# Loading a tile's frames half a tile sooner in SyncE's program

## The diff under test

SyncE's program loads the frames of tile `i+3` after it has stored `res` of tile `i+2`, in the middle of body `i`, in place of loading those of tile `i+2` at the head of body `i`. The prologue loads those of tile 2, and the last load is left out where there is no such tile. The load still waits for the matmuls on the frames before; the other engines' programs are the same.

```diff
@@ prologue
                 store_rk(0)
                 keep_rk(0)
                 store_res(1)
+                load_frames(2)
 
             def body(i, rest, ln, x, k):
-                if ln is not None:
-                    load_frames(ln)
                 if rest is not None:
                     store_rk(rest)
                 if ln is not None:
                     store_res(ln)
+                    if not (isinstance(ln, int) and ln + 1 >= TILES):
+                        load_frames(ln + 1)
                 sp.wait_ge(x_ok, 12 * i + 12)
                 sp.sem_inc(held, 1)
```

## The computation

```python
frames = xp[:, idx]                                  # windows of 256 samples, hop 128
h = einsum('bnl,lk->bnk', frames * w, Wm)            # 64 x 158 frames x 128
# attention over x = layernorm(h): per frame a sequence of 64 steps, 8 heads of 64
_, z  = scan(fw_step, W0, (q, k, v, beta))           # W += (b*(v - W k)) k^T ; z = W q
_, hs = scan(rec_step, (R0, h0), (z, rk, rv, rbeta)) # R += (b*(v - R k)) k^T ; h = z + R softmax(h)
h = h + (x + hs.reshape(...) @ W_out.T)
h = h + ffn(layernorm(h))                            # 2 shared experts, 8 routed with top 2
```

## Baseline

| | |
|---|---|
| measured, median of 3 | 7489.16 us |
| profiled execution, its time / its span | 7484.54 / 7482.3 us |
| busy: PE, DVE, ACT, POOL | 79%, 59%, 61%, 55% |
| granted TensorE clock, mean | 0.897 |
| tiles alone, then tiles beside the recurrence | to about 1000 us, then to about 5040 us |
| frames load, issue to landing, min / median / max | 1.9 / 2.7 / 15.3 us |

### Profiler output for the unedited kernel

The page is one execution under the profiler, slowest core; times in us unless marked ns, Lnnn a source line. Parts: engine busy times, 40 slices in busy tenths (PEclk is TensorE's granted clock), DMA queues, the critical chain, the costliest instruction groups (busy, mean ns, idle before and its releaser), DMA issues. The chain is left out here.

```text
span 7482.3 us, 270118 instructions
## 1 busy us (share of the span) xinstructions
PE 5941.5 (79%) x110960; PEld 5243.8 (70%) x110960; DVE 4379.5 (59%) x8175; ACT 4588.5 (61%) x12584; POOL 4137.8 (55%) x1564
## 2 busy tenths in 40 slices
PE   8898878777688787788777788776578777778999
PEld 6787767666577676677666676666477666668888
DVE  3222267677577776677676676765556666663222
ACT  4444466666576666666666566665677676675444
POOL 0000058888478887488788388886255555551000
PEclk9999989899899988899898898987789888889999
DMA  2222322222322322322221322222200111000000
GB/s 42 50 42 50 86 65 52 59 68 71 99 51 45 98 70 40 105 51 67 68 66 36 113 51 67 59 69 61 95 25 20 39 44 44 10 20 17 20 17 11
DMA packets 778799, 404.41 MB, mean 54 GB/s; under 512 B 687242, under 2 KB 728468, under 8 KB 772116
## 3 DMA queue, kind: packets, MB, share of 16 engines
q1 hardware_dynamic: 777620, 387.35, 21.6%
HBM read 188.07 MB, written 178.19 MB: 49 GB/s over the span
## 5 line engine op out<-in xcount | busy, mean ns | idle before, releaser
L317 DVE TENSOR_REDUCE sums<-prod 128x64 f32<-128x4288 f32 (+31 forms) x640 | 1951.0, 3048 | 891.7 <-issue 614.5
L290 POOL TENSOR_TENSOR prod<-KU,expo 128x3840 f32<-128x3840 f32 x160 | 1154.3, 7214 | 0.0
L290 POOL TENSOR_TENSOR prod<-SA,expo 128x3840 f32<-128x3840 f32 x160 | 1153.2, 7207 | 0.0
L1588 PE MATMUL ffn_dn<-ffn_w,ffn_hid 128*128 128x128 f32 x6400 | 884.1, 297 | 242.9 <-ACT ffn_hid L1632 237.3
L1588 PEld LDWEIGHTS ffn_dn<-ffn_w,ffn_hid 128*128 128x128 f32 x6400 | 862.5, 211 | 290.2 <-ACT ffn_hid L1632 233.3
L1632 ACT ACTIVATE ffn_hid<-ffn_up,ffn_b 128x256 f32<-128x256 f32 x1600 | 661.6, 473 | 589.1 <-PE ffn_up L1577 585.5
L275 POOL TENSOR_TENSOR prod<-KU,expo 128x576 f32<-128x576 f32 (+11 forms) x240 | 708.2, 2965 | 544.5 <-ACT expo L379 544.1
L764 PE MATMUL xps<-X,PQ 64*64 64x64 f32 x20480 | 896.5, 231 | 112.9 <-ACT PQ L1131 83.9
L791 PE MATMUL ring<-PQ 64*64 64x64 f32 x20480 | 901.3, 227 | 96.1 <-ACT kqT L1116 68.1
L764 PEld LDWEIGHTS xps<-X,PQ 64*64 64x64 f32 x20480 | 784.4, 145 | 202.3 <-issue 201.8
L1577 PE MATMUL ffn_up<-ffn_x2T,ffn_w 128*128 128x256 f32 x3200 | 830.9, 404 | 56.5 <-ACT ffn_hid L1632 54.7
(11 more groups left out here) (126 smaller groups left out, 10646.2 us busy)
## 6 DMA issues: line engine op xcount, KB each, us to landing
s_scratch<-level SPq DMA_DIRECT2D x640, 128.0 KB, 2.7
SA<-s_scratch SPq DMA_DIRECT2D x20, 2048.0 KB, 14.4
KU<-s_scratch SPq DMA_DIRECT2D x20, 2048.0 KB, 9.6
rk_scratch<-soft SPq DMA_DIRECT2D x160, 128.0 KB, 2.6
rkrow<-soft SPq DMA_DIRECT2D x80, 256.0 KB, 2.4
u_scratch<-X SPq DMA_DIRECT2D x160, 128.0 KB, 2.7
z_scratch<-zrow SPq DMA_DIRECT2D x160, 128.0 KB, 2.7
h_scratch<-Z SPq DMA_DIRECT2D x80, 256.0 KB, 3.2
```

Of the source, the lines that this page charges most:

```text
L290: pool.tensor_tensor(self.value_columns(g, t, m, D), self.state_of(g, t)[:, m:D, :], self.expo[g][:, m:D].unsqueeze(2).to_broadcast([P, D ...
L317: dve.tensor_reduce(self.sums[g][:, t % 2, :], self.value_columns(g, t, 0, columns(t)).rearrange("p s d -> p d s"), AX_X, ALU.add).then_in ...
L1588: last = pe.matmul(dn[e % 2][:, k * IN:(k + 1) * IN], hid[e % 2][:, f, k * P:(k + 1) * P], w2[:, e, f, :], start=(f == 0), stop=(f == FC - 1))
```

## Forecast, written ahead of the run

The prediction took the stops of all computing engines for late frames at group boundaries as kernel time: 62 us at four boundaries plus perhaps 3 us of small waits, so 7489 less 65 is 7424 us, 8 in 10 between 7402 and 7452.

## Measured

Faster: a run takes 1.2% less time than it did.

The changed kernel takes 7401.69 us (median of 4; 7393.23 to 7415.29) against 7493.22 us for the kernel before, run beside it (median of 4; 7478.4 to 7504.33). The ratio is 0.9884, with a 95% interval of 0.987 to 0.9898: 87 us faster by the ratio on 7493, between 76 and 97. The profiled execution of the changed kernel took 7415.29 us, its span is 7413.1 us, against 7484.54 and 7482.3 us before.

The account below looks back on a forecast made before the run.

Parts of the forecast that it names:

- main term: At four group boundaries, frames issued ahead of the group's loads end a wait of about 15.6 us each, giving 62 us.
- The gain at each of these points (boundaries) was priced by DVE's wait, not by TensorE's: Near 2000 us, TensorE's next causal products need values DVE had ready at 2014, so DVE's 16.79 us counts, not TensorE's 22.33.
- The small waits for frames inside the groups: Away from the boundaries, besides the unavoidable first load, waits for frames are small and mostly hidden, worth perhaps 3 us.
- The second scan (the recurrence) may take the time back within the next tiles: Recurrence sets each group's pace, so the stop returns as waits: about 7489 or 7495 us; within 0.3% 0.05, slower 0.01.
- The moved load adds nothing: Issuing frames half a tile before the boundary adds nothing: same transfer, same bytes, and the buffer is free there.

## Afterwards

### Why the prediction was right in its main term and too small in its second

The prediction was 7424 us, a gain of 65 us, with a range from 7402 to 7452; measured were 7401.69 us in the first rounds, at the lower edge of the range (0.3 us under it as a time; the ratio 0.9884 on the 7489.16 us that the prediction started from gives 7402.3), and 7412.81 us in the second.

**The main cause.** Before, at four points where a finished group of 16 tiles is loaded for the second scan, SyncE issued the next frames behind the group's 22 loads of 256 KB to 2 MB. DVE waited 15.2, 16.8, 14.2 and 16.3 us there, and at the second of them, between 2016 and 2030 us, no engine computed at all. With the frames issued ahead of these loads at those four points alone, and everywhere else as before, the kernel took 7427.16 us against 7495.97, 68.8 us of the gain. With those four points alone put back, the changed kernel took 7475.99 us, and kept 20.0 us of its gain.

**The gain at each of these points (boundaries) was priced by DVE's wait, not by TensorE's (right).** TensorE sat 23.3, 22.3, 16.9 and 21.6 us, in sum 84.2; DVE's waits are 62.5 in sum; the tiles across the boundaries became shorter by 13.6, 17.1, 14.3 and 19.3 us, in sum 64.3, where 62 was predicted. TensorE's next products need values from DVE, so part of its stop would have been there anyway; that step is read from the program, and no run tests it alone. The prediction put the whole delay of the frames down to the group's loads, issued and moved ahead of them. At the two middle boundaries 5.4 and 5.6 us of it lay behind a jump in SyncE's program, which the last section shows.

**The small waits for frames inside the groups are mostly hidden, worth perhaps 3 us (wrong).** This is the term that was mis-sized. They were worth 17.0 us in four tiles of the pair of traces, and 20.0 us (ratio 0.9975, interval 0.9965 to 0.9985) when the early load was kept inside the groups and the boundaries were put back. Over six traces these four tiles take 250.3 to 252.0 us in sum with the early load and 265.8 to 268.7 us without it. The 3 us is about what DVE shows, 1.0 and 1.8 us of waiting for them. In these four tiles, the tenth of each group, TensorE's waits for frames were 4.56, 1.23, 3.75 and 4.04 us, 13.6 in sum, and the tiles became 4.8, 2.7, 7.4 and 2.1 us shorter. So TensorE's wait was nearer to the gain there than DVE's, in sum and not tile by tile; why single tiles gained more or less than their wait wasn't settled. In the other 56 tiles of the groups, where TensorE had waited 5.4 us for frames in all, nothing was gained: 3676.0 us in sum before, 3674.8 after. There these waits were hidden, as predicted. DVE's wait was the right measure at the boundary, where DVE had run out of work. With 16 to 20 in place of 3 the sum would have been 78 to 82 us, or 7411 to 7407.

**The second scan (the recurrence) may take the time back within the next tiles (a rival that fell).** The tiles behind the boundaries took 62.9, 62.2, 62.5 and 60.6 us, and 62.7, 62.8, 63.0 and 62.7 before. The second scan is interleaved with the tiles in each engine's program, and it stood still with them.

**The moved load adds nothing (nearly right).** In the 15 tiles that run without the second scan, three traces with the load in mid-tile have 54.2 to 54.3 us a tile and three without it 54.0 to 54.1: some 3 us in all, far below the gain.

**What stays open.** The pair of profiled executions differs by 69.2 us only (7482.3 to 7413.1), less than the 76 to 97 of the timed runs. The tiles had gained 76.5 us by the last store of `u` (at 5200.1 us before, 5123.6 after); what follows, the end of the second scan and the feed-forward stage, took 7.3 us longer (2289.5 against 2282.2). The last section says what the traces show of that. Whether it is tied to the change stays open, and 7415.29 was the slowest of the changed kernel's four runs.

### What to carry to other kernels

A small load that an engine needs soon, issued in one program order with large loads needed later, waits for their issue and their bytes, and moving it a few microseconds in the order can be worth as much as moving it by half a stage: 4 us of lead over the group's loads gave the same boundary tiles (295.9 us in sum) as 41 us (299.3). Look for it in what the computing engines waited for, and then in the order of issues ahead of that load. The landing times alone mislead: the load that took longest to land (15.3 us, where the median was 2.7) cost TensorE 0.67 us, while two of the costly ones landed 7.4 and 7.0 us after an issue that itself came late, and cost it 22.3 and 16.9 us. To price such a wait, ask in each place which engine has nothing else to do: at the boundaries the gain was DVE's wait (62.5 us for 64.3), in the tenth tile of each group it came nearer to TensorE's (13.6 us for 17.0), and DVE's list read for both would give 3 us inside the groups in place of 16 to 20.

### What the runs showed of the hardware

With the frames issued behind the first twelve of a group's loads, those 96 KB took 14.6 us to land, while the DMA engines moved 402 to 444 GB/s. SyncE is slowed as well: the first of the group's issues takes 0.36 us, and later ones take up to 5.36 us at the boundary near 2000 us and up to 6.92 us at the one near 3080. In SyncE's timeline of the kernel before:

```profile
1991.84 0.36 SPq L241 DMA_DIRECT2D KU<-rk_scratch  x1
...
2002.05 5.36 SPq L215 DMA_DIRECT2D SA<-s_scratch  x1
```

The last of these issues ends at 2016.78, and the frames go out at 2022.65. Most of that gap is not an issue. SyncE's instructions of line 548, the head of its loop over groups, with duration (ns, three times) and first and last start (us), in 2016:2023:

```profile
L548 SPq COMPARE_BRANCH  x1: 50/50/50, 2016.9 to 2016.9; - x1
L548 SPq FUSED_REGOPS  x1: 65/65/65, 2022.3 to 2022.3; - x1
```

SyncE jumps back to the head of the loop, whose body holds sixteen tiles written out, and its next instruction starts 5.4 us later. At the boundary near 3080 us it is 5.6 us, and in the changed kernel 5.3 and 5.5 us at the same places, where no frames wait behind it any more. At the last boundary, where the loop ends and SyncE doesn't jump, the next instruction starts at once and the frames go out 0.3 us after the last large load; the jumps of the first loop, whose body holds one tile, take 0.2 us (0.26 at most). What makes the long jump slow wasn't tested; at the one near 2017 us the DMA engines are full (share 1.02 in 2016 to 2024 us). So a small load placed last pays in the issue and in the transfer, and here at two of four boundaries for a jump as well.

The length of what follows the tiles differs between executions by more than I had expected. From the last store of `u`, which SyncE issues once in each tile, to the end it took 2282.2 us in the kernel before and 2274.2 us with the boundaries put back, but 2289.5, 2292.0, 2291.8 and 2290.3 us in the changed kernel, with the boundary alone, in the changed kernel again, and with the frames between the steps' and the states' loads. The four long ones are the traces in which the stop at the boundaries is gone or nearly so, and the two short ones are those that have it, so a tie to the change isn't excluded. Against one speaks that the profiled executions differ in another way too: among their kernels' runs, three of the long ones were the slowest and the fourth the second slowest, with the boundaries put back it was the fastest of nine, and in the kernel before only 2 of 16 other runs were faster. The part of this stretch that shows a difference is the end of the second scan. In windows of the changed kernel, and then of the kernel before, about the same work stands in these lines (stretch, its length, busy us and instructions of PE, PEld, DVE, ACT and POOL, then granted clock, DMA share, GB/s):

```profile
6624.00:6684.00 60.00, 42.89 (x241) 38.71 (x241) 39.81 (x64) 40.77 (x103) 29.22 (x10) 0.80 0.06 14
6684.00:6744.00 60.00, 48.15 (x309) 44.09 (x308) 29.26 (x61) 28.85 (x78) 6.74 (x2) 0.91 0.08 23
```

```profile
6700.00:6760.00 60.00, 40.58 (x250) 36.75 (x249) 39.61 (x68) 41.24 (x104) 30.10 (x10) 0.86 0.06 14
6760.00:6820.00 60.00, 50.84 (x338) 46.83 (x337) 26.48 (x81) 32.27 (x83) 6.17 (x2) 0.94 0.08 23
```

The granted clock is 0.80 and 0.91 against 0.86 and 0.94: more of it at 1.2 GHz, with PE busy to about the same degree. The three other traces with a long last part have 0.79 to 0.80 in the first of these windows too, and the one with the boundaries put back 0.88. So executions with the same instructions in this part differ by 7 to 18 us, and the granted clock is what the records show beside it; which sets off which wasn't tested. That is why the parts of this change were added up from tile times and medians, and not from the difference of two spans.
